# A two-layer transformer kernel on eight cores: weights in five later transfers, GpSimd constants placed one by one, other fillers, three own tiles early, last chunks of 256/128/128

**Trace summary.** How to read it: one execution, slowest core, us unless ns; L and a number is a source line. 1 busy time by engine, 2 the same in 40 slices (tenths; PEclk the granted TensorE clock), 3 DMA queues, 4 the chain that set the end, 5 groups by cost and what they waited for, 6 DMA issues and landing times.

```text
span 361.8 us, 8117 instructions; the slowest of 8 cores (354.9 to 361.8 us)
## 1 busy us (share of the span) xinstructions
PE 314.4 (87%) x3041; PEld 146.0 (40%) x3041; DVE 270.7 (75%) x548; ACT 232.8 (64%) x387; POOL 91.6 (25%) x233
## 2 busy tenths in 40 slices
PE   1896985789399979899999999999999998999994
PEld 0784442233144436553333444333436332233253
DVE  8579787487568875899989899998535899891043
ACT  3362454377379864567798774469697774789921
POOL 4401342237930140371102232121030200200011
PEclk9999589599889977999999999999999999899998
DMA  5053439000000000005400004000000000000000
GB/s 117 1 174 97 169 66 276 22 2 2 0 2 1 3 2 0 0 21 154 95 2 3 2 2 108 24 2 4 0 2 2 3 3 2 2 3 1 2 2 29
DMA packets 15310, 12.70 MB, mean 35 GB/s; under 512 B 3032, under 2 KB 15016, under 8 KB 15144
## 3 DMA queue, kind: packets, MB, share of 16 engines
q1 hardware_dynamic: 14984, 11.97, 11.7%
q10 hardware_dynamic: 288, 0.21, 0.3%
HBM read 6.83 MB, written 5.18 MB: 33 GB/s over the span
## 4 chain that ended last, share of the span: by engine, by line
PE 57%; DVE 17%; issue 9%; ACT 7%; POOL 7%; DMA 3%; POOLq 0%; DVEq 0%; SPq 0%; ACTq 0%
PE ps L1043 15%; PE ps L1002 8%; PE ps L1025 8%; DVE l_negp L892 7%; PE ps L987 3%; PE ps L1546 3%; ACT l_pT L854 3%; PE ps L1532 3%; PE ps L1078 3%; PE ps L1149 3%; DMA Qs<-l_mrows 3%; PE ps L1551 2%; DVE m_work L1453 2%; DVE m_work L1138 2%; PE ps L1159 2%
## 5 line engine op out<-in xcount | busy, mean ns | idle before, releaser
L892 DVE TENSOR_REDUCE l_negp<-ps 128x2 f32<-128x1024 f32 (+3 forms) x144 | 165.5, 1174 | 23.8 <-PE ps L1002 12.6
L854 ACT ACTIVATE l_pT<-ps 128x1024 f32<-128x1024 f32 (+1 forms) x144 | 136.9, 976 | 29.7 <-PE ps L1025 26.0
L1043 PE MATMUL ps<-l_pT,vs 128*9 128x256 f32 (+1 forms) x1152 | 87.4, 383 | 0.1
L1002 PE MATMUL ps<-Ks,Qs 48*128 48x512 bf16 (+3 forms) x352 | 59.3, 354 | 10.9 <-ACT l_mrows L871 5.4
L1025 PE MATMUL ps<-Qs,Ks 51*128 51x256 bf16 (+1 forms) x576 | 55.7, 275 | 3.5 <-DVE l_negp L892 2.2
L1132 POOL TENSOR_TENSOR n_rs<-n_ve,neg_half 128x2 f32<-128x2 f32 x24 | 17.0, 708 | 104.4 <-DVE n_ve L1126 104.1
L1002 PEld LDWEIGHTS ps<-Ks,Qs 48*128 48x128 bf16 x352 | 17.0, 96 | 47.9 <-issue 37.1
L1025 PEld LDWEIGHTS ps<-Qs,Ks 51*128 51x128 bf16 x576 | 20.0, 96 | 39.4 <-issue 16.8
L841 POOL TENSOR_SCALAR_AFFINE_SELECT l_pT<-l_pT 128x512 f32<-128x512 f32 x32 | 20.5, 646 | 47.5 <-ACT l_pT L854 47.4
L829 POOL CAST l_mparts<-l_negm 128x8 bf16<-128x8 f32 x28 | 5.4, 192 | 103.9 <-DVE l_negm L898 87.1
L1043 PEld LDWEIGHTS ps<-l_pT,vs 128*9 128x9 f32 x1152 | 18.6, 89 | 31.4 <-issue 22.6
(11 more groups left out here) (152 smaller groups left out, 417.9 us busy)
## 6 DMA issues: line engine op xcount, KB each, us to landing
w_sb<-in_w_pack SPq DMA_DIRECT2D x1, 1600.0 KB, 10.4
Ks<-scr_k SPq DMA_DIRECT2D x4, 288.0 KB, 5.8
Qs<-l_mrows SPq DMA_DIRECT2D x56, 3.0 KB
scr_q<-Ks SPq DMA_DIRECT2D x2, 384.0 KB, 3.1
scr_k<-Ks SPq DMA_DIRECT2D x2, 384.0 KB, 3.2
Ks<-scr_k SPq DMA_DIRECT2D x8, 96.0 KB, 2.5
Qs<-scr_q SPq DMA_DIRECT2D x6, 96.0 KB, 2.2
Qs<-scr_q SPq DMA_DIRECT2D x2, 288.0 KB, 5.0
```

The source lines that it names most:

```text
L854: act.activation(dst, src, ACT.Exp, scale=SCALE).then_inc(exped, 1)
L892: dve.tensor_reduce(dst, src, AX_X, ALU.max, negate=True).then_inc(reduced, 1)
L1002: last = pe.matmul(outs[par], Qs[s.layer][r:r + PRODUCT_ROWS, s.g * PAIRS + h2, qs:qs + P], Ks[s.layer][r:r + PRODUCT_ROWS, s.g * PAIRS + ...
L1043: last = pe.matmul(pv_ps[VCOLS * h:VCOLS * h + HD + 1, x.lo:s.nq], vs[s.layer][:, x.kt, s.g * GH + h, :], pT[m % PRING][:, h, x.lo:s.nq], ...
```

**Starting point.**

| | before |
|---|---|
| median of 3 runs | 362.07 us (360.17 to 364.58) |
| profiled execution | 363.48 us, span of its slowest core (core 6) 361.8 us |
| spans of the cores | 354.9 to 361.8 us |
| granted TensorE clock | 0.935 (core 6) to 0.963 (core 3) |
| busy, core 6 | PE 314.4 us (87%), DVE 270.7 (75%), ACT 232.8 (64%), POOL 91.6 (25%) |
| chain that ended last | PE 57%, DVE 17%, issue 9%, ACT 7%, POOL 7%, DMA 3% |
| DMA | 12.70 MB, mean 35 GB/s |
| transfer of the weights | 1 issue, 1600.0 KB, 10.4 us to landing |

**Reference program.**

```python
B, S, D, H = (4, 1024, 128, 16); HD = 8; FF = 512; NUM_ITERS = 8; DT = 0.1
def _forward(x, qkv_w, qkv_b, out_w, out_b, g_attn, b_attn, g1, b1, g2, b2, w_ctx, w_x, b_inl, ff_w1, ff_b1, ff_w2, ff_b2):
    b, s, d = x.shape
    xn = _ln(x, g_attn, b_attn)
    qkv = (xn @ qkv_w + qkv_b).reshape(b, s, 3, H, HD)
    qkv = jnp.transpose(qkv, (2, 0, 3, 1, 4))
    q, k, v = (qkv[0], qkv[1], qkv[2])
    scores = jnp.einsum('bhqd,bhkd->bhqk', q, k) / np.sqrt(HD).astype(np.float32)
    causal = jnp.triu(jnp.ones((s, s), dtype=bool), 1)
    scores = jnp.where(causal[None, None], -jnp.inf, scores)
    attn_w = jax.nn.softmax(scores, axis=-1)
    attn = jnp.einsum('bhqk,bhkd->bhqd', attn_w, v)
    attn = jnp.transpose(attn, (0, 2, 1, 3)).reshape(b, s, d)
    attn = attn @ out_w + out_b
    x = x + attn
    ctx = attn.reshape(b * s, d)
    xs = _ln(x, g1, b1).reshape(b * s, d)
    vs = jnp.zeros_like(xs)

    def step(carry, _):
        xs, vs = carry
        u = jnp.tanh(ctx @ w_ctx + xs @ w_x + b_inl)
        vn = vs + DT * (u - xs - vs)
        xn_ = xs + DT * vn
        return ((xn_, vn), None)
    (xs, vs), _ = jax.lax.scan(step, (xs, vs), None, length=NUM_ITERS)
    x = x + xs.reshape(b, s, d)
    h = _ln(x, g2, b2)
    h = jax.nn.gelu(h @ ff_w1 + ff_b1, approximate=False)
    x = x + (h @ ff_w2 + ff_b2)
    return x

def _L0_ffn_ref(x, weight, disha):
    R = 64
    result = jnp.einsum('bsd,od->bso', x, weight)
    r = disha.shape[0]
    pooled = x.reshape(*x.shape[:-1], x.shape[-1] // r, r).sum(axis=-2)
    return result + pooled @ disha

def _L1_attn_ref(x, Wqkv, bqkv, Wout, bout):
    B, S, E, H = (4, 256, 128, 16)
    HD = E // H
    b, s, e = x.shape
    qkv = x @ Wqkv + bqkv
    qkv = qkv.reshape(b, s, H, 3 * HD)
    q, k, v = (qkv[..., :HD], qkv[..., HD:2 * HD], qkv[..., 2 * HD:])
    scores = jnp.einsum('bqhd,bkhd->bhqk', q, k) / jnp.sqrt(jnp.float32(HD))
    attn = jax.nn.softmax(scores, axis=-1)
    out = jnp.einsum('bhqk,bkhd->bqhd', attn, v).reshape(b, s, e)
    return out @ Wout + bout

def _L1_ffn_ref(hidden_states, W1, b1, W2, b2):
    HIDDEN = 128
    INTER = 512
    h = jax.nn.relu(jnp.einsum('bsh,hi->bsi', hidden_states, W1) + b1)
    return jnp.einsum('bsi,ih->bsh', h, W2) + b2
x = L0_attn_x
x = _layernorm(x + _L0_attn_ref(x, L0_attn_qkv_w, L0_attn_qkv_b, L0_attn_out_w, L0_attn_out_b, L0_attn_g_attn, L0_attn_b_attn, L0_attn_g1, L0_attn_b1, L0_attn_g2, L0_attn_b2, L0_attn_w_ctx, L0_attn_w_x, L0_attn_b_inl, L0_attn_ff_w1, L0_attn_ff_b1, L0_attn_ff_w2, L0_attn_ff_b2), axis=-1)
x = _layernorm(x + _L0_ffn_ref(x, L0_ffn_weight, L0_ffn_disha), axis=-1)
x = _layernorm(x + _L1_attn_ref(x, L1_attn_Wqkv, L1_attn_bqkv, L1_attn_Wout, L1_attn_bout), axis=-1)
x = _layernorm(x + _L1_ffn_ref(x, L1_ffn_W1, L1_ffn_b1, L1_ffn_W2, L1_ffn_b2), axis=-1)
return x
```

**Patch.** The weights behind the first three are loaded by five transfers, each an entry of the order with an earliest time in the model (50, 56, 62, 68 and 110 us), counted on three semaphores. GpSimd's constants become a stream `set` of single entries, placed by the model with a bonus of -1.593, each with its own wait. Fillers are now decided by the columns TensorE has worked recently in the model, may be up to six, may be inserted where they don't fit the gap, take the row or column tiling of their neighbours, and have other places to write to. Own tile 2 becomes a range of its own whose keys 0 to 767 also come early; own tile 3 is the last range. A step of `key` and `weigh` with 128 queries covers two key tiles, so that it keeps 256 columns. The last stage has three chunks, of 256, 128 and 128 tokens, with ReLU on VectorE for all of the first two; its first two chunks share bank 7. Several bonuses of the order are changed. The constants for `row_ones` are counted on one semaphore.

```diff
@@ -48,7 +48,7 @@
 
 FIRST_CHUNKS = ((0, 2), (2, 2), (4, 2), (6, 2))
 MID_CHUNKS = FIRST_CHUNKS
-LAST_CHUNKS = ((0, 2), (2, 2))
+LAST_CHUNKS = ((0, 2), (2, 1), (3, 1))
@@ -56,8 +56,10 @@
 PRING = 5
 
 EARLY_END = 768
+STEP_COLS = 256
 RANGES = (((0, 256, 0, 256), (256, 256, 0, 512), (512, 256, 0, 768), (768, 256, 0, SEQ)),
-          ((0, 256, 0, EARLY_END), (0, 256, EARLY_END, SEQ), (256, 256, 0, SEQ)))
+          ((0, 256, 0, EARLY_END), (256, P, 0, EARLY_END), (0, 256, EARLY_END, SEQ), (256, P, EARLY_END, SEQ),
+           (256 + P, P, 0, SEQ)))
@@ -89,6 +91,10 @@
     _at += _w
 W_COLS = _at
 W_FIRST = 3 * D
+
+W_PARTS = [(W_AT[a][0], sum(W_AT[b]), n, at) for a, b, n, at in (
+    ("o0", "x", 0, 50.0), ("f1", "f1", 1, 56.0), ("f2", "f2", 1, 62.0), ("lin", "o1", 1, 68.0), ("g1", "g2", 2, 110.0))]
+W_SEMS = [sum(1 for part in W_PARTS if part[2] == n) * 16 for n in range(3)]
+def relu_on_dve(b, j):
+    return b < len(LAST_CHUNKS) - 1 or j % 2 == 1
...
         for q, s in enumerate(self.seqs):
             self.first_step[q], self.key_first[q] = len(self.step), len(self.key_unit)
-            for kt in range(s.k0 // P, s.k1 // P):
+            nk = STEP_COLS // s.nq
+            for kt in range(s.k0 // P, s.k1 // P, nk):
                 lo = max(0, kt * P - s.q0) if s.layer == 0 else 0
                 cut = s.layer == 0 and kt * P >= s.q0
-                self.key_unit += [(len(self.step), pairs) for pairs in pairs_by_width(s.nq - lo)]
-                self.step.append(Step(q, kt, lo, cut))
+                self.key_unit += [(len(self.step), pairs) for pairs in pairs_by_width(nk * (s.nq - lo))]
+                self.step.append(Step(q, kt, nk, lo, cut))
                 self.step_last.append(len(self.key_unit) - 1)
@@ -193,10 +205,11 @@
              + ["scale3", "turn3", "lin", "scale4", "turn4", "own_q", "k", "q", "k2", "q2", "v", "own"])
 LAST_STEPS = ["turn_attn", "out", "norm5", "scale5", "yb", "turn5"] + [("up", j) for j in range(FT)] + ["down", "scale6"]
 
@@ -235,14 +248,16 @@
 DMA_MB_US = 0.205
 
 BONUS = {
-    ("max", "pe"): 0.2, ("key", "pe"): 0.109, ("weigh", "pe"): -0.062, ("out", "pe"): 0.424,
-    ("turn", "pe"): 0.441, ("turn", "act"): 0.3, ("turn", "sp"): 2.156, ("weigh", "act"): 0.194,
-    ("out", "dve"): -0.083, "mid": (0.361, 0.4, 0.46, 0.605), "last": (-0.104, 1.016), "first": 1.056}
-AHEAD = 0.264
+    ("max", "pe"): 0.18, ("key", "pe"): 0.136, ("weigh", "pe"): -0.062, ("out", "pe"): 0.394,
+    ("turn", "pe"): 0.245, ("turn", "act"): 0.237, ("turn", "sp"): 1.985, ("weigh", "act"): 0.194,
+    ("out", "dve"): 0.15, "mid": (0.361, 0.196, 0.401, 0.439), "last": (0.039, 0.368, 0.613), "first": 1.149,
+    "set": -1.593}
+AHEAD = 0.245
 
 IN_SLOTS = ("max", "key", "place", "turn_max", "turn_out")
 IN_WEIGH_BANK = ("weigh",)
-WARM_GAP = 0.3
+
+WINDOW_US, WARM_LEVEL, WARM_LEAST, WARM_SPARE, WARM_MOST = 3.41, 4456, 2398, 0.264, 6
 
...
@@ -289,6 +304,9 @@
                     ("load", 1, n, part) for part in range(len(groups))]
         for b in range(len(LAST_CHUNKS)):
             streams["last", b] = [("last", name, b) for name in LAST_STEPS]
+        streams["weights"] = [("weights", n) for n in range(len(W_PARTS))]
+        streams["set"] = ([("set", "halves"), ("set", "ones0")] + [("set", "wx", k) for k in range(1, ITERS)] + [
+            ("set", "lin"), ("set", "ones1"), ("set", "blank"), ("set", "picks0"), ("set", "picks1")])
         for layer in range(2):
...
@@ -671,8 +728,10 @@
     def landing(self, entry, start, end):
         kind = entry[0]
         if kind == "turn_max":
-            return end + 1.5
-        if kind == "load":
+            return max(end, self.dma_free) + 1.5
+        if kind == "weights":
+            size = (W_PARTS[entry[1]][1] - W_PARTS[entry[1]][0]) * P * 4e-6 * 1.28
+        elif kind == "load":
@@ -687,33 +746,58 @@
         self.dma_free = max(self.dma_free, start + 1.2) + size / DMA_MB_US
         return max(end + 1.5, self.dma_free + 0.6)
 
-    def warm(self, start, entry):
-
+    def busy_until(self, name):
+
+        if name == "spare":
+            return 0.0 if HOLD_FROM in self.ends and len(self.ends.get(HOLD_TO, [])) < 2 else None
+        if ("first", "k", len(FIRST_CHUNKS) - 1) not in self.ends:
+            return 0.0
+        if ("last", "turn_attn", 0) in self.ends:
+            return None
+        self.own_had, job = ("first", "k", len(FIRST_CHUNKS) - 1), 2
+        for b in range(len(MID_CHUNKS)):
+            if b != HELD_CHUNK and ("mid", "turn_attn", b) in self.ends:
+                self.own_had, job = ("mid", "v", b), 1
+        found = self.ends[self.own_had] if self.own_had in self.ends else []
+        return found[job] if len(found) > job else None
+
+    def warm(self, start, mode):
+
+        if self.free["pe"] < 4.0:
+            return
+        begin = start - WINDOW_US
+        self.worked = [x for x in self.worked if x[0] > begin - 1.0]
+        missing = WARM_LEVEL - sum(cols for t, cols in self.worked if t > begin)
+        if missing <= 0:
+            return
         gap = start - self.free["pe"]
-        count = int((gap - WARM_GAP + DUMMY_US) / DUMMY_US) if gap > WARM_GAP else 0
-        if count < 1 or self.free["pe"] < 4.0:
+        fits = max(0, int((gap - WARM_SPARE) / DUMMY_US))
+        most = fits if missing < WARM_LEVEL - WARM_LEAST else max(fits, 1 + int((missing - WARM_LEVEL + WARM_LEAST) / BANK))
+        count = min(-(-int(missing) // BANK), most, WARM_MOST)
+        if count < 1:
             return
-        firsts = [self.ends.get(("first", name, len(FIRST_CHUNKS) - 1), []) for name in "qkv"]
-        if [len(x) for x in firsts] != [3, 3, 2]:
+        now, tail = self.free["pe"] + 0.15, ("last", "turn_attn", len(LAST_CHUNKS) - 1) in self.ends
+        open_slots = [] if tail else [(self.slot_free[i], i) for i in range(RING)
+            if self.slot_free[i] is not None and self.slot_free[i] < now and not (i == HELD and self.wanted())]
+        own, spare = self.busy_until("own"), self.busy_until("spare")
+        half = open_slots and "half" in (mode, self.mode)
+        where = ("ring" if half else "own" if own is not None and own < now else "spare" if spare is not None else
+                 "ring" if open_slots else "tail" if tail else None)
+        if where is None:
             return
-        after = self.ends.get(("mid", "v", len(MID_CHUNKS) - 1), [])
-        if len(after) == 2 and ("last", "turn_attn", 0) not in self.ends and after[1] < self.free["pe"]:
-            where = "side"
-        else:
-            ring = 1 if ("last", "turn_attn", len(LAST_CHUNKS) - 1) in self.ends else RING
-            open_slots = [(self.slot_free[i], i) for i in range(ring)
-                          if self.slot_free[i] is not None and not (i == HELD and self.wanted())]
-            if not open_slots or min(open_slots)[0] > self.free["pe"]:
-                return
-            where = "ring"
+        shape = "half" if half else "quarter" if "quarter" in (mode, self.mode) else "full"
         self.warmed += 1
-        at = self.free["pe"] + (SWITCH_US if self.mode != "full" else 0)
-        entry = ("warm", where, self.warmed, count)
+        entry = ("warm", where, self.warmed, count, shape)
         if where == "ring":
             self.slot[entry] = min(open_slots)[1]
             self.before[entry] = self.had[self.slot[entry]]
+        elif where == "own":
+            self.before[entry] = self.own_had
         self.order["pe"].append(entry)
-        self.mode = "full"
+        at = self.free["pe"] + (SWITCH_US if self.mode != shape else 0)
+        for n in range(count):
+            self.worked.append((at + n * DUMMY_US, BANK))
+        self.mode = shape
         self.free["pe"] = at + DUMMY_US * count
 
 
...
@@ -976,15 +1072,27 @@
 
     def tensor(pe, entry):
         if entry[0] == "warm":
-            _, where, _, count = entry
-            if where == "side":
-                to = ps[:, SIDE_BANK * BANK:(SIDE_BANK + 1) * BANK]
-                pe.wait_ge(handed.v_made[1], len(MID_CHUNKS))
+            _, where, _, count, shape = entry
+            if where == "ring":
+                released(pe, program.before[entry])
+                to = slot(entry)
             else:
-                released(pe, program.before[entry])
-                to = slot(entry)[:, 0, :]
+                if where == "own":
+                    own_released(pe, program.before[entry])
+                at = {"own": SIDE_BANK, "spare": 2 * HELD + 1, "tail": PV_BANK}[where] * BANK
+                to = ps[:, at:at + BANK].unsqueeze(1)
+            moving = ident_bf.unsqueeze(1).to_broadcast([P, BANK // P, P])
             for _ in range(count):
-                pe.matmul(to, ident_bf, ident_bf.unsqueeze(1).to_broadcast([P, BANK // P, P]), start=True, stop=True)
+                if shape == "full":
+                    pe.matmul(to[:, 0, :], ident_bf, moving, start=True, stop=True)
+                elif shape == "half":
```

(147 more changed lines are left out.)

125 lines of the change are left out of this document (76 added, 49 removed).

**Predicted.** TensorE was taken to bound most of the kernel, with two long holes in the first third and a serial tail. Sum: 362 - 5 - 5 - 2 - 4 + 5 = 351 us, range 341 to 361.

**Outcome.** The kernel now needs 6.2% less time.

| | before | after |
|---|---|---|
| median, same chip | 363.13 us (360.17 to 364.58, 4 runs) | 340.13 us (339.55 to 341.10, 4 runs) |
| ratio | | 0.9379, 95% interval 0.931 to 0.9448 |
| slowest core of the profiled execution | core 6, 361.8 us | core 4, 339.0 us |
| granted TensorE clock, all cores | 0.935 to 0.963 | 0.992 to 1.000 |
| PE busy / DVE / ACT / POOL, slowest core | 314.4 / 270.7 / 232.8 / 91.6 us | 297.0 / 277.6 / 235.7 / 100.7 us |

The kernel became 6.2% faster. The forecast had 11 us of gain (362 to 351 us), and 23.0 us were measured. The cores also lie closer together, 336.4 to 339.0 us instead of 354.9 to 361.8 us: in the profiled executions the slowest core gained 22.8 us and the median of the eight cores 20.5 us.

A forecast was written before the change was run, and what follows sets the result against it.

The forecast's parts named there:

- layer 1's new shape: Last chunk of 128 tokens wins 4 us in the tail; 128-query steps and eight more sequences are charged 5 us.
- The places of the waits: TensorE's two long holes in the first third: rows of maxima behind the weights, and GpSimd's block of constants until 97.19 us.
- The size of the two waits: 5 us gained from the hole at 62 to 70 us and 5 us from the one at 90 to 100 us.
- How long the small transfer waits: Rows of maxima: with weights in five pieces, the longest wait behind one should be some 2 to 3 us, before 9.18 us.
- The clock and the fillers: From 120 to 140 us, clock 0.76 loses about 4.8 us; better fillers and an early third own tile return 2 us.
- The tail: Last attention output turn to the end, 15.4 us for 256 tokens: 128 tokens halve several times there, gaining 4 us.
- The charge for narrow steps: 128-query steps cost 4 us over 32 steps, key side perhaps 2, eight more sequences about 2; 5 us charged.
- The way to the other side: From 160 us, early-filled holes only move work onto nearly full TensorE and VectorE: about 367 us; chance of slower 0.08.

**Why the forecast had the direction right and the size wrong.**

The kernel went from 363.1 to 340.1 us, where 351 us (341 to 361) had been forecast. The main cause of the gain is that two waits of TensorE in the first 100 us are gone: a tiny transfer that waited behind 1.6 MB of weights, and a block of GpSimd work ahead of the first normalisation of the middle stage. With both put back and everything else kept, the kernel took 355.1 us, 15.0 us more than the changed one. Two steps of the forecast failed most, by 5.0 and 6.9 us: the two waits were sized at 10 us together instead of 15.0 us, and layer 1's new shape, entered as a loss of 1 us (4 us won in the tail, 5 us charged for narrow steps), won 5.9 us.

- **The places of the waits: right.** The forecast named both from the chain of waits and the windows. With the weights alone in one transfer again the kernel took 346.9 us (6.7 us more), with the block of constants alone put back 349.2 us (9.1 us more).
- **The size of the two waits: too small.** They were entered at 5 us each, beside TensorE's idle time in two windows (3.75 of 8 us and 6.24 of 10 us); they were worth 15.0 us together. An idle hole also takes the clock behind it. With the weights in one transfer TensorE idles 4.06 us until the rows of maxima have landed, the clock is 0.50 from 62 to 66 us, and the same eight matmuls of attention weights times values then take 1.04 us instead of 0.62 us; the delay grows from 3.8 us at the end of the wait to 5.6 us some 30 us later. With the block put back TensorE is busy 2.83 of 10 us, and the next 10 us run at a granted clock of 0.55, near the lower of its two levels (1.2 and 2.4 GHz). With both put back TensorE waits 8.3 us more at the two places, and the recurrence begins 13.0 us later. The window of before had shown the clock (0.50 from 62 to 70 us). The forecast read that number, gave the holes no term for it, and entered the clock once, as 2 us, from a later stretch. The Trainium skill, "TensorE: Matmul & The Clock Gate", Part 1, says that "the default state is throttled, and activity releases the throttle"; the trace agrees, with 1.04 us after the hole against 0.62 us without one. The window from 62 us on also cut off the front of the first hole: from 58 to 62 us TensorE was busy only 2.05 of 4 us.
- **How long the small transfer waits: partly wrong.** It was expected to wait 2 to 3 us behind one of the five pieces. No piece is ahead of it: the first is issued at 54.29 us, the rows at 51.30 us. But the loads of keys and queries are, and it lands after 5.71 us, against 9.18 us before and 8.87 us with the weights alone put back. So only 3 to 3.5 us of its wait were the weights; the gain came although the wait was only shortened, because the rows now land at 57.8 us and TensorE had other work until about 58 us. The Trainium skill, "DMA: Bandwidth & Descriptors", Queues, rings and completion order, has descriptors consumed in ring order on each engine; the trace agrees, as 3 KB issued right behind 1,600 KB take 8.87 us to land.
- **The clock and the fillers: too small, and at another place.** The forecast's 2 us were for the stretch from 120 to 140 us, where the slowest core had a clock of 0.76. With the old filler rule back the kernel took 344.8 us, 4.7 us more (2.8 us by the spans of the slowest cores), and its clock was 0.90 and 0.93 from 20 to 60 us instead of 1.00; from 120 to 140 us it was 1.00 even so. The new rule did not earn its share by itself: with fillers and bonuses new but the waits and layer 1 as before, the kernel took 361.4 us, beside 361.8 us for the kernel before. The 0.76 was also not the clock of the kernel but of one core: three other cores had 1.00 there and ended 5.7 to 6.9 us earlier. In the changed kernel the slowest core has 0.91 there. That evening out is in the gain of 22.8 us of the slowest core against 20.5 us of the median core.
- **The tail: right.** From the turn of the last attention output to the end are 11.4 us with the last chunk of 128 tokens and 15.4 us with 256: the 4 us of the forecast.
- **The charge for narrow steps: wrong.** 5 us were charged because one group of attention weights times values with 128 columns stood in the chain with 0.34 us and one with 256 columns with 0.55 us. That compared two single pieces of a chain. Over the whole kernel the groups read 58.3 + 25.1 us with the narrow steps and 77.7 + 6.5 us without. Eight records of 256 columns keep TensorE busy for 0.607 us (58.3 us over 96 such sets) and eight of 128 columns for 0.314 us (25.1 over 80): half the columns, about half the time. With layer 1's shape put back (own tiles 2 and 3 in one range, last chunks of 256 and 256) the kernel took 346.0 us, 5.9 us more than the changed one: the tail's 4.0 us and the rest with nothing to pay back.
- **The way to the other side: did not happen.** The forecast feared that work moved out of the holes would come back on the full engines behind 160 us. At the last step of the recurrence the changed kernel was still 18.2 us ahead (17.2 us for the median core).

Undone one at a time, the terms are 15.0 + 4.7 + 5.9 = 25.6 us, more than the 23.0 us measured, because they are not independent. Three of the kernels give a path on which nothing is counted twice. From the kernel before (361.8 us) the new fillers and bonuses bring nothing measurable (361.4 us), layer 1's shape then brings 6.2 us (355.1 us), and the two waits bring the last 15.0 us (340.1 us). On this path the 4.7 us of the filler rule lie inside the 15.0 us: the rule pays only once the holes are gone. The 1.3 us that are left to 23.0 us are the kernel before itself, which took 361.8 us beside one set of runs and 363.1 us beside the other. What own tile 2's early range does by itself is open, as it was undone only together with the last chunks.

**What to carry to other kernels.**

Price an idle hole of TensorE as its length plus what runs at the lower clock behind it: here 3.8 us of later landing became 5.6 us, and 6.6 us of idle time cost 8 to 9 us. A microsecond that is gained early reaches the end only if nothing later waits for something else: here 18.8 us at the first step of the recurrence were still 18.2 us at the last, but 5.9 us that new fillers and bonuses had won with the waits in place had become 2.6 us. Look at a window on every core before pricing its clock. Take the price of a narrower tile from the busy time of its whole group divided by its count, never from one piece of a chain.

**What the runs showed of the hardware.**

- A 3 KB transfer issued right behind 1,600 KB on the same queue landed after 8.87 us, the 1,600 KB themselves after 10.7 us; with the weights in pieces of 192 to 512 KB (2.7 to 4.4 us each to land) all issued behind it, it still took 5.71 us, with loads of keys of 288 KB issued just ahead, which took 7.0 us. In both kernels the same eight loads of keys and queries, 96 or 288 KB each, stand ahead.
- After 4.06 us of idle time the next matmuls ran at the lower clock level (a granted clock of 0.50 from 62 to 66 us, 1.04 us for 0.62 us), although TensorE had run at a clock of 1.00 from 50 to 58 us.
- With fillers of 34 half-height matmuls, 22 full ones and 4 of quarter width in place of 81 full ones, 12.2 us (the last 4 not counted) instead of 24.3 us, the clock was 0.992 to 1.000 on all cores. From 160 to 240 us 26 of the half-height ones and 2 full ones stand where the old rule put 28 full ones, and the clock is 1.00 with either. How much a half-height filler counts for the clock by itself is not shown.
- Cores that run the same program were granted different clocks in the same stretch: from 120 to 140 us of the kernel before 0.76 on core 6, 0.83 on core 5, 0.91 on cores 0, 2 and 4, and 1.00 on cores 1, 3 and 7. The spans were 361.8, 358.9, 356.9 to 359.0 and 354.9 to 356.1 us in the same order.
